# Weight scaling on ScalarE, and an output bias added at the FIR copy-out

**Trace summary.** How to read it: one execution, slowest core, us unless ns; L and a number is a source line. 1 busy time by engine, 2 the same in 40 slices (tenths; PEclk the granted TensorE clock), 3 DMA queues, 4 the chain that set the end, 5 groups by cost and what they waited for, 6 DMA issues and landing times.

```text
span 4128.0 us, 130030 instructions
## 1 busy us (share of the span) xinstructions
PE 4015.4 (97%) x49346; PEld 3121.3 (76%) x49346; DVE 2615.0 (63%) x4586; ACT 2447.0 (59%) x3801; POOL 1407.3 (34%) x1104
## 2 busy tenths in 40 slices
PE   7999999999999999999999999999999999999996
PEld 7999999999999997666666666666666666666662
DVE  7566666666666665666666666666666666666666
ACT  5777777777777774365464464474464464464464
POOL 3111111111111113354344344344444444454441
PEclk9999999999999999999999999999999999999998
DMA  2354444454445446643543544544544544544532
GB/s 69 90 138 130 132 132 131 130 132 133 131 130 132 132 131 142 144 121 88 137 117 87 137 114 92 133 117 94 129 120 95 128 117 96 131 112 99 133 89 68
DMA packets 366307, 486.35 MB, mean 118 GB/s; under 512 B 30049, under 2 KB 292449, under 8 KB 341601
## 3 DMA queue, kind: packets, MB, share of 16 engines
q1 hardware_dynamic: 362928, 484.73, 47.6%
q10 hardware_dynamic: 3248, 0.24, 0.1%
HBM read 350.65 MB, written 134.22 MB: 117 GB/s over the span
## 4 chain that ended last, share of the span: by engine, by line
PE 81%; DVE 8%; issue 6%; ACT 4%; DVEq 0%; ACTq 0%; POOL 0%; DMA 0%; SPq 0%; POOLq 0%
PE bank L891 19%; PE bank L701 19%; PE bank L693 13%; PE bank L874 11%; PE bank L686 6%; PE bank L910 5%; PE bank L928 5%; PE bank L919 3%; DVE gate L1515 2%; DVE split L1407 1%; ACT rawc L1013 1%; ACT t_gate L1100 1%; ACT t_gate L1128 1%; PE bank L880 1%; DVE t_out L1527 1%
## 5 line engine op out<-in xcount | busy, mean ns | idle before, releaser
L891 PE MATMUL bank<-split,w_hi 128*128 128x512 f32 x4608 | 1210.9, 408 | 0.0
L652 POOL TENSOR_TENSOR split<-rawc,split 64x640 fp32r<-64x640 f32 (+1 forms) x512 | 785.0, 1533 | 801.5 <-DVE split L1407 762.0
L891 PEld LDWEIGHTS bank<-split,w_hi 128*128 128x128 f32 x4608 | 835.3, 190 | 189.6 <-issue 19.6
L1275 DVE TENSOR_TENSOR gate<-gate,bank 128x512 f32<-128x512 f32 x1024 | 634.9, 682 | 524.5 <-ACT gate L1036 524.2
L1486 DVE SCALAR_TENSOR_TENSOR gate<-bank,col_o,t_gate 64x512 f32<-64x512 f32 x512 | 380.5, 743 | 791.1 <-ACT t_gate L1100 732.7
L1100 ACT ACTIVATE t_gate<-bank,col_o 64x512 f32<-64x512 f32 x512 | 350.3, 684 | 894.0 <-PE bank L891 889.3
L701 PE MATMUL bank<-t_out,gate 128*64 128x67 f32 x24576 | 798.5, 223 | 2.2 <-ACT gate L1045 2.2
L701 PEld LDWEIGHTS bank<-t_out,gate 128*64 128x64 f32 x24576 | 762.3, 136 | 35.4 <-issue 1.5
L693 PE MATMUL bank<-t_out,res 64*128 64x134 f32 x8192 | 772.2, 278 | 0.4 <-DVE gate L1275 0.4
L693 PEld LDWEIGHTS bank<-t_out,res 64*128 64x128 f32 x8192 | 721.6, 187 | 18.4 <-issue 0.5
L607 POOL TENSOR_TENSOR res<-res,rawc 128x512 f32<-128x512 f32 x256 | 266.4, 1041 | 1252.8 <-PE bank L686 1244.5
(11 more groups left out here) (149 smaller groups left out, 3204.3 us busy)
## 6 DMA issues: line engine op xcount, KB each, us to landing
rawc<-l_out SPq DMA_DIRECT2D x192, 576.0 KB, 7.5
res<-in_x SPq DMA_DIRECT2D x256, 256.0 KB, 3.1
l_out<-res SPq DMA_DIRECT2D x256, 256.0 KB, 2.3
stage<-l_out SPq DMA_DIRECT2D x512, 128.0 KB, 3.0
res<-l_out SPq DMA_DIRECT2D x128, 512.0 KB, 7.0
out_y<-t_out SPq DMA_DIRECT2D x256, 256.0 KB, 3.1
rawc<-l_out SPq DMA_DIRECT2D x64, 544.0 KB, 7.1
stage<-in_L_conv_pw_w ACTq DMA_DIRECT2D x4, 32.0 KB, 3.4
```

The source lines that it names most:

```text
L652: pool.tensor_tensor(low, rawc[lanes, slot, half * HALF_ROWS + lo:half * HALF_ROWS + hi, :], low, ALU.subtract).then_inc(split_done, 1)
L891: mm = nc.tensor.matmul(acc[:, :], w_hi[:, t, :], window(slice(0, P), i % 2, t), start=False, stop=(t == 8), skip_group_check=True)
L1275: nc.vector.tensor_tensor(zc, zc, Z_BANKS[2 * i + c][:, :], ALU.max).then_inc(z_ready, 1)
```

**Timings so far.**

| What | Value |
| --- | --- |
| Median of the runs | 4126.19 us |
| The profiled execution's own time, and its span | 4130.76 us, 4128.0 us |
| TensorE matmul busy | 4015.4 us, 97% |
| VectorE busy | 2615.0 us, 63% |
| ScalarE busy | 2447.0 us, 59% |
| GpSimd busy | 1407.3 us, 34% |
| Copy-out of the last FIR stage, VectorE, L1286 | 256 times, mean 691 ns |
| 200 to 1500 us (FIR): busy TensorE, VectorE, ScalarE | 1300.0, 817.2, 920.6 us of 1300 |
| 3800 to 3990 us (batches): the same | 187.7, 121.7, 110.4 us of 190 |
| Chain that ended last: TensorE, VectorE, ScalarE | 81%, 8%, 4% |

**Task.**

```python
# layer 0: bias, up by 2, 12-tap FIR, leaky ReLU, 12-tap FIR, down by 2
x = L0(x)
# layer 1, per batch; ln2d normalises each channel over its pixels
y = simple_gate(dwconv3(pw(ln2d(x, ln1_w, ln1_b), pw1_w, pw1_b), dw_w, dw_b))
w = sigmoid(pw(y.mean(axis=(2, 3), keepdims=True), sca_w, sca_b))
y = pw(y * w, pw2_w, pw2_b)
x = x + beta1 * y
y2 = pw(simple_gate(pw(ln2d(x, ln2_w, ln2_b), pw3_w, pw3_b)), pw4_w, pw4_b)
out = x + beta2 * y2
```

**Modification.** Four things are done. The scaling of `wbd2` by `attn` goes from VectorE to ScalarE, right behind the sigmoid. The output bias is no longer added by a ScalarE pass over each of the 256 output blocks; the store waits for the VectorE sum. Instead the copy-out of the last FIR stage becomes an addition of the bias of each channel. For this four vectors are loaded to all partitions, and three VectorE operations at the start make a table of 128 partitions by 1024 elements from them.

```diff
+        rows = sb("rows", [P, 4, C])
+        outb_bc = sb("outb_bc", [P, B, C])
...
+            for n, src in enumerate((pw2_b, beta1.rearrange("a c h w -> (a c h w)"), pw4_b,
+                                     beta2.rearrange("a c h w -> (a c h w)"))):
+                sp.dma_start(rows[:, n, :], src.partition_broadcast(P)).then_inc(rows_landed, 16)
...
-                sp.wait_ge(outb_ready, b * TAIL + q * 2 + 2)
+                sp.wait_ge(sum_ready, b * TAIL + q * 2 + 2)
...
-                if j >= 3:
-                    o = j - 3
-                    act.wait_ge(sum_ready, n - 2)
-                    nc.scalar.activation(t_out[:, o // 2 % 2, o % 2, :], t_out[:, o // 2 % 2, o % 2, :],
-                                         ACT.Identity, bias=col[:, OUTB:OUTB + 1]).then_inc(outb_ready, 1)
...
+                        act.wait_ge(attn_ready, b)
+                        nc.scalar.activation(wbd2_b[:, :], wbd2[:, :], ACT.Copy,
+                                             scale=attn[:, :]).then_inc(w2_ready, 1)
...
+            dve.wait_ge(rows_landed, 64)
+            prep(nc.vector.tensor_tensor(rows[:, 0, :], rows[:, 0, :], rows[:, 1, :], ALU.mult))
+            prep(nc.vector.tensor_tensor(rows[:, 2, :], rows[:, 2, :], rows[:, 3, :], ALU.mult))
+            prep(nc.vector.tensor_tensor(outb_bc[:, :, :], rows[:, 0, :].unsqueeze(1).to_broadcast([P, B, C]),
+                                         rows[:, 2, :].unsqueeze(1).to_broadcast([P, B, C]), ALU.add))
+            outb_flat = outb_bc[:, :, :].rearrange("p b c -> p (b c)")
+
+            def out_bias(at, n):
+                return outb_flat[:, bass.ds(at, n)].unsqueeze(2).to_broadcast([P, n, W])
...
-                    nc.vector.tensor_copy(y[:, k, :, :].rearrange("p m w -> p (m w)"),
-                                          bank[4][:, :]).then_inc(y_ready, 1)
+                    nc.vector.tensor_tensor(y[:, k, :, :], bank[4][:, :].rearrange("p (m w) -> p m w", w=W),
+                                            out_bias(v * 4, 4), ALU.add).then_inc(y_ready, 1)
...
-                    if tail and i == 0:
-                        dve.wait_ge(attn_ready, b)
-                        nc.vector.tensor_scalar(wbd2_b[:, :], wbd2[:, :], attn[:, :], None,
-                                                ALU.mult).then_inc(w2_ready, 1)
```

More of the change, by code:

```diff
@@ L174, in build @@
         col = sb("col", [P, 16])
-        LN1W, LN1B, SCAB, PW2B, LN2W, LN2B, PW3B1, PW3B2, PW4B, BETA1, BETA2, OUTB = range(12)
+        LN1W, LN1B, SCAB, LN2W, LN2B, PW3B1, PW3B2, BETA1, BETA2 = range(9)
+        rows = sb("rows", [P, 4, C])
+        outb_bc = sb("outb_bc", [P, B, C])
         col_o = sb("col_o", [P, 4])
@@ L274, in build @@
         sum_ready = sem("sum_ready")
-        outb_ready = sem("outb_ready")
+        rows_landed = sem("rows_landed")
         out_stored = [sem(f"out_stored{i}") for i in range(2)]
@@ L991, in _ @@
             col_load(SCAB, sca_b.rearrange("(c a) -> c a", a=1))
-            col_load(PW2B, pw2_b.rearrange("(c a) -> c a", a=1))
             col_load(LN2W, ln2_w.rearrange(vec4))
@@ L996, in _ @@
             col_load(PW3B2, pw3_b.rearrange("(c a) -> c a", a=1), C)
-            col_load(PW4B, pw4_b.rearrange("(c a) -> c a", a=1))
             col_load(BETA1, beta1.rearrange(vec4))
@@ L1121, in ffn_block @@
                     act.wait_ge(w3_ready, b * 4 + 4)
[L1122 to L1129, removed]
-                if j >= 3:
-                    o = j - 3
-                    act.wait_ge(sum_ready, n - 2)
-                    nc.scalar.activation(t_out[:, o // 2 % 2, o % 2, :], t_out[:, o // 2 % 2, o % 2, :],
-                                         ACT.Identity, bias=col[:, OUTB:OUTB + 1]).then_inc(outb_ready, 1)
+                if not (isinstance(b, int) and b == 0 and j < 2):
+                    act.wait_ge(gate2_ready, n - 1)
+                for half in range(2):
+                    act.wait_ge(u_done, n * 2 + 1 + half)
+                    to, of = slice(C * half, C * half + C), slice(C - C * half, P - C * half)
+                    nc.scalar.activation(t_gate2[to, j % 2, :], bank[5 + half][of, :], ACT.Identity,
+                                         bias=bias3[of, 1:2]).then_inc(tgate2_ready, 1)
             def batch(b, conv, tail, nxt):
@@ L1148, in batch @@
                                              bias=col[:, SCAB:SCAB + 1]).then_inc(attn_ready, 1)
+                        act.wait_ge(attn_ready, b)
+                        nc.scalar.activation(wbd2_b[:, :], wbd2[:, :], ACT.Copy,
+                                             scale=attn[:, :]).then_inc(w2_ready, 1)
                     if tail and i == LN2_AT + 1:
                         sqrt_var(b - 1)
-                    if tail and FFN_AT <= i < FFN_AT + TAIL + 3:
+                    if tail and FFN_AT <= i < FFN_AT + TAIL:
                         ffn_block(b - 1, i - FFN_AT)
@@ L1259, in weights_out @@
                         prep(nc.vector.tensor_copy(wbd4[lanes, own], mats[lanes, 3 * P + C:4 * P]))
[L1260 to L1266, removed]
+                    dve.wait_ge(vector_landed, 16 * 18)
                     dve.sem_inc(consts_ready, 1)
@@ L1331, in unit @@
                             dve.wait_ge(g_stored[1 - slot], (u + slot) * 8 - 16)
-                        nc.vector.tensor_copy(y2[:, 1 - slot, :, :].rearrange("p m w -> p (m w)"),
-                                              bank[4][:, :]).then_inc(g_y_ready, 1)
+                        nc.vector.tensor_tensor(y2[:, 1 - slot, :, :],
+                                                bank[4][:, :].rearrange("p (m w) -> p m w", w=W),
+                                                out_bias(u * 4 - 4, 4), ALU.add).then_inc(g_y_ready, 1)
                 each_unit(dve, unit, True)
```

**Estimate beforehand.** TensorE, busy for 97% of the span, was taken to bound the kernel, with gains only where it stands still and at the ends. 4126.2 - 13 - 5 + 1.8 - 0.7 = 4109 us, between 4100 and 4119.

**Effect.** Run time went down by 1.0%.

The kernel after takes 4085.02 us (four runs, 4083.72 to 4086.53) against 4126.32 us of the kernel before (four runs). The ratio is 0.9898, with a 95% interval of 0.9885 to 0.9911: faster by 41.3 us. The profiled execution has a span of 4084.7 us.

The account below looks back on a forecast made before the run.

Parts of the forecast that it names:

- The scaling term: Pointwise 2: scaling on ScalarE brings the weights some 0.9 us sooner, against waits of about 1.0 us; 13 us come back.
- the feed-forward term: Feed-forward blocks: of 24 us of gate waits outside the last pass, most follow VectorE's own queue; 5 us come back.
- the copy-out of the last FIR stage: FIR copy-out: a like two-operand read takes 682 ns against 691 ns for the copy, so nothing changes.
- The feared slowing of the 256 units: FIR copy-out longer or leaky step delayed: each unit loses 0.15 us, 38 us in all, about 4147 us; slower 0.06.
- The start: Kernel start, VectorE on the path: table about 1.2 us and two small products 0.5 us, plus 1.8 us.
- At the end: Kernel end: the last bias pass of 0.72 us goes, minus 0.7 us.

**Why the prediction had the direction right and the size wrong.**

The main cause of the 41.3 us that the change gained is that the ScalarE bias pass stood, in two slots of every four, ahead of work that the next split and the next feed-forward gate depended on. With a pass of the same length put back into the changed kernel, reading a constant and waited for by nobody, the kernel took 4111.89 us instead of 4085.02 us, and TensorE's wait for the feed-forward gate went from 20.1 us back to 43.1 us. The rest came from the weight scaling: that move alone made the kernel before 14.6 us faster (4112.2 against 4126.82 us). With the scaling moved first the two add up: 26.9 and 14.6 are 41.5 us.

The scaling term was right in size. The prediction took 13 us for it, from TensorE's 14.0 us of waits for the scaled weights; its move alone gave 14.6 us, and in the whole change the wait fell to 1.3 us. The operation takes 0.40 us on ScalarE, where 0.32 us was estimated. One reading under it was wrong: VectorE was said to sit ready for the attention vector. It did so in four of sixteen batches. At a turn of the batch loop it came late itself, cast a chunk of rows first, and began the scaling 0.62 us after the vector was there. So the scaled weights now come about 1.6 us sooner (0.43 us after the vector, not 2.06 us), where the prediction had 0.9 us; that the size came out was partly luck, since little more than the wait of about 1.0 us could come back.

The step that failed is the feed-forward term. The prediction took TensorE's 24 us of waits for the feed-forward gate in the batches, said that most follow VectorE's own queue, and gave 5 us to the bias pass. It is true that VectorE ran without a pause just ahead of those waits. But the queue was late because it had been started late: VectorE's last idle time ahead of it ended when ScalarE delivered for the convolution's gate, and ScalarE was behind by a pass of 0.72 us. All of the waits in the batches went, and the term measured 27 us. What was needed was to compare the shift with the waits: the gate came about 1.2 us sooner where TensorE had waited 0.54 to 1.14 us, in two places of each batch. Half of those 1.2 us was the earlier start. The other half was not in the prediction at all: the GpSimd subtraction, which also follows a ScalarE operation, moved out from beside VectorE's cast, whose mean went from 934 to 854 ns. With the constant pass put back in all four slots it was 934 ns again; with it in slots 0 and 1 alone, which are not ahead of that split, it was 855 ns, and the time was that of the changed kernel (ratio 0.9898 for both). The Trainium skill says of this, in "SBUF — State Buffer", section "SBUF: two separate sides", that VectorE in some modes and GpSimd take turns at a shared port, for whole instructions. The trace agrees in that the same two casts took 1.71 us where GpSimd ran beside them for 0.94 us, and 2.29 us where it did for 1.53 us.

The prediction took nothing for the copy-out of the last FIR stage, and that was right: 691 ns with the bias and 691 ns without. The feared slowing of the 256 units did not come. The start was nearly right: the two products and the table of biases took 2.5 us instead of 1.8 us, and the first FIR operation of VectorE began 2.1 us later (40.9 against 38.8 us). At the end the pass of 0.72 us went as said; from the last attention vector to the end the profile became 2.6 us shorter in all, and the rest of that was not traced.

The prediction also treated the two halves as independent. They are not. With the scaling left on VectorE and the bias moved, the kernel took 4150.87 us, 24 us more than before. The output store, which no longer waited for the pass, began 0.24 us instead of 3.09 us after the last sum of a batch; VectorE's first operation of the next batch then came 5.7 us after the last of the one before, not 3.0 us; and the scaled weights, made behind it, kept TensorE waiting 42.2 us. At one such turn the granted clock was 0.50, the lower level of 1.2 GHz, in the four microseconds behind a wait of 3.25 us. That the earlier store is what delays VectorE there was argued from the rows and not tried by itself. On ScalarE the scaling does not stand behind that gap. So the bias half was worth 27 us with the scaling on ScalarE (4112.2 to 4085.02 us) and cost 24 us without it: of the whole change no half may be judged alone.

**What to carry to other kernels.**

When the bottleneck engine waits for an engine whose queue is full, ask what that queue itself had waited for one step earlier: an operation elsewhere that seems to fill idle time may set its start. Compare the wait with the shift, since a wait shorter than the shift vanishes whole. And where a transfer is released earlier, suspect what else needs the DMA engines at that moment, a loop's turn above all, before a small operation is left behind it; here that link fits the rows but was not tried by itself.

**What the runs showed of the hardware.**

A turn of the batch loop cost VectorE about 3.0 us between two operations (36.1 us in 12 turns) while the DMA engines were mostly idle at its start, and 5.9 us (71.3 us in 12 turns) while they were full; with the constant ScalarE pass put back into the changed kernel it was 7.1 us. At the last boundary, where the code runs straight on, it cost 0.1 us. The Trainium skill says in "Runtime: NRT & Kernel Launch", section "Instruction fetch mechanics", that a taken branch out of the instructions at hand forces a DMA fetch before the engine can go on. The trace agrees with one packet of the instruction queue in each gap; that the packet was slowed by the store and the loads was not tried.

A scaling of 128x128 elements took VectorE 0.29 us when alone and 1.43 us beside a GpSimd operation in the twelve turns of the batch loop; on ScalarE it took 0.40 us in every batch.
